# The first attention's lead-in placed in the last group steps, with the padding blocks issued before the store waits

**Trace summary.** How to read it: one execution, slowest core, us unless ns; L and a number is a source line. 1 busy time by engine, 2 the same in 40 slices (tenths; PEclk the granted TensorE clock), 3 DMA queues, 4 the chain that set the end, 5 groups by cost and what they waited for, 6 DMA issues and landing times.

```text
span 1288.7 us, 34563 instructions
## 1 busy us (share of the span) xinstructions
PE 1024.2 (79%) x11974; PEld 625.1 (49%) x11974; DVE 825.1 (64%) x2168; ACT 697.3 (54%) x1395; POOL 613.6 (48%) x886
## 2 busy tenths in 40 slices
PE   3378768877778734999988888889889889889877
PEld 1255455545555422888854444444444444444433
DVE  4566665565575542555577778777767777778760
ACT  4166655565476212444436666656656566566654
POOL 3124554455445363222246556656656556566621
PEclk9597886788797665999978999989988898899987
DMA  4217432233323138777711111111111111111110
GB/s 121 82 36 108 67 58 43 41 58 61 45 41 55 30 42 165 208 226 221 212 51 27 35 43 37 30 38 35 31 38 35 28 42 31 32 42 36 28 32 25
DMA packets 135626, 84.30 MB, mean 65 GB/s; under 512 B 39936, under 2 KB 122752, under 8 KB 135552
## 3 DMA queue, kind: packets, MB, share of 16 engines
q1 hardware_dynamic: 124160, 55.98, 18.3%
q0 software_dynamic: 11392, 27.35, 10.1%
HBM read 49.02 MB, written 33.73 MB: 64 GB/s over the span
## 4 chain that ended last, share of the span: by engine, by line
PE 56%; issue 13%; DVE 12%; ACT 8%; another core or an unknown queue 6%; POOL 2%; DMA 2%; SPq 1%; DVEq 0%; ACTq 0%; POOLq 0%
PE bank L666 49%; DVE rowmin L1138 6%; PE bank L704 2%; PE bank L948 1%; ACT rows L1628 1%; ACT gxb L1613 1%; ACT prob L1542 1%; PE bank L787 1%; ACT Vexp L1586 1%; DVE QKT L1129 1%; PE bank L862 1%; DMA places<-spots 1%; PE bank L760 1%; ACT hnT L1557 1%
## 5 line engine op out<-in xcount | busy, mean ns | idle before, releaser
L1138 DVE TENSOR_REDUCE rowmin<-bank 128x2 f32<-128x512 f32 x512 | 330.6, 685 | 134.3 <-PE bank L666 92.5
L1542 ACT ACTIVATE prob<-bank 128x512 f32<-128x512 f32 x512 | 292.0, 603 | 186.1 <-PE bank L666 134.0
L666 PE MATMUL bank<-QKT 32*128 32x256 f16 x2048 | 201.6, 291 | 75.7 <-DVE rowmin L1138 54.2
L666 PEld LDWEIGHTS bank<-QKT 32*128 32x128 f16 x2048 | 70.0, 96 | 206.8 <-DVE rowmin L1138 93.3
L666 PE MATMUL bank<-prob,V 128*25 128x256 f32 x2048 | 149.0, 412 | 0.3 <-ACT prob L1542 0.3
L592 POOL DMA_INDIRECT xa<-expert_out,place x128 | 125.4, 980 | 46.6 <-issue 31.0
L552 POOL DMA_INDIRECT token_rows<-rows,spots x128 | 126.0, 984 | 42.1 <-issue 34.0
L500 POOL TENSOR_TENSOR sq<-feat 128x512 f32<-128x512 f32 x32 | 33.3, 1042 | 168.0 <-ACT feat L1513 168.0
L1687 ACT ACTIVATE hmid<-bank,wrow,up_scale 128x512 f32<-128x512 f32 x80 | 58.1, 774 | 90.7 <-PE bank L666 90.7
L1183 DVE TENSOR_REDUCE smax<-bank 128x16 f32<-128x512 f32 x64 | 43.8, 685 | 83.3 <-PE bank L666 43.7
L606 POOL DMA_DIRECT2D expert_out<-y x40 | 30.3, 757 | 118.0 <-DVE y L1419 114.5
(11 more groups left out here) (222 smaller groups left out, 2105.5 us busy)
## 6 DMA issues: line engine op xcount, KB each, us to landing
xrow<-token_rows SPq DMA_DIRECT2D x40, 258.0 KB, 3.3
wrow<-weight_rows SPq DMA_DIRECT2D x40, 257.0 KB, 3.4
expert_out<-y POOLq DMA_DIRECT2D x40, 256.0 KB, 3.0
token_rows<-xrow SPq DMA_DIRECT2D x16, 258.0 KB
xg<-in_L_attn_x SPq DMA_DIRECT2D x64, 64.0 KB
x_in<-in_L_attn_x SPq DMA_DIRECT2D x32, 128.0 KB
xa<-in_L_attn_x SPq DMA_DIRECT2D x64, 64.0 KB
out_base<-acc SPq DMA_DIRECT2D x64, 64.0 KB
```

The lines of the kernel that those rows point to most:

```text
L666: return pe.matmul(o, l, r, start=start, stop=stop, skip_group_check=True)
L1138: dve.tensor_reduce(rowmin[h // 8][:, :, h % TILE_ROWS, h // TILE_ROWS % HALF], row_scores[i % 3][:].rearrange("p (s t) -> p s t", s=ST), ...
L1542: act.activation(prob[:, h % 8].rearrange("p t s -> p (t s)"), col_scores[h % 2][:], ACT.Exp, scale=exp_register).then_inc(s_exp, 1)
```

**Timings so far.**

- median of 3 runs: 1301.34 us (1281.92 to 1305.17)
- time of the profiled execution: 1290.37 us
- span of the profiled execution: 1288.7 us
- TensorE matmul busy: 1024.2 us (79%)
- VectorE busy: 825.1 us (64%)
- ScalarE busy: 697.3 us (54%)
- GpSimd busy: 613.6 us (48%)
- mean granted TensorE clock: 0.852 of full speed
- group steps: from the start to about 470 us
- between the last router choice and the first block's matmul: 470 to 505 us
- the 40 blocks of the experts: 505 to about 649 us
- attention over the positions: about 649 us to the end

**Task.**

```python
xn = layernorm(x)                            # (32, 256, 128)
# branch 1: attention over the 256 positions of a batch, 16 heads of 8 features
qc, kc = q - mean(q), k - mean(k)
scores = qc @ kc.T / D + var(q) * var(k) / D
a1 = softmax(scores) @ v @ Wo
# branch 2: attention over the 32 batches at one position (causal), then a mixture of experts
x1 = xn + causal_attention(layernorm(xn) * ln1_w + ln1_b) @ out_proj_w.T + out_proj_b
hn2 = layernorm(x1) * ln2_w + ln2_b
top2 of softmax(hn2 @ router_w.T)            # 8 experts, 2 per token
a2 = x1 + sum over the 2 experts of gate * (gelu(hn2 @ w1[e]) @ w2[e])
out = x + a1 + a2
```

**Modification.**

`first_steps` is gone. Its parts are put into the group steps 14 to 16 (`GROUPS - 2` to `GROUPS`) of each engine: batch 0's statistics, normalised x, transposes, projection and features in step 14, batch 1's and batch 0's stacked transposes in steps 15 and 16, and the first four row scores of batch 0 behind them; VectorE takes their maxima after the block table. Batches 0 and 1 use two PSUM banks (`x_bank`) that are free then. x of batch 1 is loaded with the weights at the start. GpSimd's features of batch 1 run behind the last group step. On the SyncE queue the waits for the landing of `out_base` and `places` now stand behind the issue of the 40 blocks' loads, so that the pads wait only for the lists' ends (`s_ending`).

```diff
--- before.py
+++ after.py
@@ -85,15 +85,6 @@
     if not isinstance(b, int):
         return (True,) * 5
     return tuple(0 <= b + d < NB for d in range(-1, 4))
-
-
-def first_steps(step, before={}):
-
-
-    for b in range(-3, -1):
-        if b in before:
-            before[b]()
-        step(b, b % 2)
 def rest_steps(eng, step):
@@ -454,6 +445,10 @@
         s_y = sem("s_y")
         s_yd = [sem(f"s_yd{k}") for k in range(YBUFS)]
+        def x_bank(n):
+
+            return {0: misc[0], 1: bank[3]}[n] if isinstance(n, int) and n < 2 else misc[1]
+
         block = ctx.enter_context(nc.Block())
         @block.gpsimd
@@ -565,11 +560,17 @@
                 pool.sem_clear(s_pool)
                 if isinstance(g, int) and g == -1:
                     attention_scales()
+                if isinstance(g, int) and g == GROUPS - 2:
+                    scale_x(0)
                 if tail:
                     scales2(g)
...
                 if late:
                     scatter(g - 1, 1 - p, 1)
+                if isinstance(g, int) and g == GROUPS - 2:
+                    features_stack(0, 0)
+                if isinstance(g, int) and g == GROUPS - 1:
+                    scale_x(1)
                 if ahead:
                     scales(g + 3)
                 if tail:
@@ -654,7 +655,7 @@
                     pool.wait_ge(s_vones, q + 1)
             run_groups(pool, group_step)
-            first_steps(step)
+            features_stack(1, 1)
             store_blocks()
             rest_steps(pool, step)
@@ -671,16 +672,18 @@
             def xn_transposes(n, p):
                 pe.wait_ge(s_xn, n + 1)
                 if isinstance(n, int) and n == 0:
-                    pe.wait_ge(s_spot, GROUPS)
+                    pe.wait_ge(s_vexp, GROUPS)
+                if isinstance(n, int) and n == 1:
+                    pe.wait_ge(s_sdiff[3], GROUPS)
                 for st in range(ST):
-                    ins = pe.transpose(misc[1][:, st * P:(st + 1) * P], xn[:, st, :], ident[:])
+                    ins = pe.transpose(x_bank(n)[:, st * P:(st + 1) * P], xn[:, st, :], ident[:])
                 ins.then_inc(s_xt_ps, 1)
...
                 if isinstance(n, int) and n == 0:
                     pe.wait_ge(s_wqk, 1)
-                out = misc[1][:].rearrange("p (a s e) -> p s a e", a=2, s=ST)
+                out = x_bank(n)[:].rearrange("p (a s e) -> p s a e", a=2, s=ST)
                 for st in range(ST):
                     ins = mm(out[:, st], xnT[p][:, st * P:(st + 1) * P], wqk[:].rearrange("p a h d -> p a (h d)"))
                 ins.then_inc(s_qk_ps, 1)
@@ -695,8 +698,7 @@
                 if k == 0:
                     pe.wait_ge(s_stack, n + 1)
                     if isinstance(n, int) and n == 0:
-                        pe.wait_ge(s_vexp, GROUPS)
-                        pe.wait_ge(s_zeroed, 2)
+                        pe.wait_ge(s_zeroed, 1)
                 for a in range(2):
                     for g in range(HALF):
                         for st in range(ST):
@@ -910,6 +912,10 @@
                 if tail:
                     causal_out(g)
                     keep_warm(4)
+                if isinstance(g, int) and g == GROUPS - 2:
+                    xn_transposes(0, 0)
+                if isinstance(g, int) and g == GROUPS - 1:
+                    stack_transposes(0, 0, 0)
                 if norm:
                     hn_transposes(g + 2)
                 if tail:
@@ -919,6 +925,16 @@
                 if tail:
                     keep_warm(4)
                     h2_transposes(g, p)
+                if isinstance(g, int) and g == GROUPS - 2:
+                    project_qk(0, 0)
+                if isinstance(g, int) and g == GROUPS - 1:
+                    xn_transposes(1, 1)
+                if isinstance(g, int) and g == GROUPS:
+                    project_qk(1, 1)
+                    for i in range(LEAD):
+                        row_ready(0, i)
+                        for st in range(ST):
+                            row_pass(0, 0, i, st)
                 if isinstance(g, int) and g == -1:
                     expert_setup()
@@ -973,6 +989,8 @@
             def blocks():
+                pe.wait_ge(s_spot, GROUPS)
+                pe.wait_ge(s_zeroed, 2)
                 pe.wait_ge(s_half[0], 1)
                 pe.wait_ge(s_feat, 2)
                 pe.wait_ge(s_max, 4)
@@ -1287,8 +1304,12 @@
                 if late:
                     make_x1(g - 1, 1 - p)
                     x1_statistics(g - 1)
+                if isinstance(g, int) and g == GROUPS:
+                    half_out(0, 0, 0)
                 if tail:
                     score_maxima(g, 2)
+                if isinstance(g, int) and GROUPS - 2 <= g < GROUPS:
+                    x_statistics(g + 2 - GROUPS, g % 2)
                 if norm:
                     group_statistics(g + 2, p)
                 if tail:
@@ -1470,13 +1491,12 @@
                 ins.then_inc(s_zeroed, 1)
                 dve.wait_ge(s_zeroed, 1)
-            def clear_pv():
-                dve.memset(pv_bank[:], 0.0).then_inc(s_zeroed, 1)
-
             zero()
             run_groups(dve, group_step)
             block_table()
-            first_steps(step, {-3: clear_pv})
+            for i in range(LEAD):
+                take_max(0, i)
+            dve.memset(pv_bank[:], 0.0).then_inc(s_zeroed, 1)
             blocks()
             rest_steps(dve, step)
@@ -1504,14 +1524,14 @@
                 act.wait_ge(s_xt_ps, n + 1)
                 if positive(n - 1):
                     act.wait_ge(s_v_ps, n - 1)
-                act.copy(xnT[p][:], misc[1][:, 0:NS]).then_inc(s_xt, 1)
+                act.copy(xnT[p][:], x_bank(n)[:, 0:NS]).then_inc(s_xt, 1)
             def features(n):
...
                     act.wait_ge(s_stack, n)
                 act.copy(feat[:].rearrange(flat)[:, :, 0:D],
-                         misc[1][:].rearrange("p (g d) -> p g d", d=D)).then_inc(s_feat, 1)
+                         x_bank(n)[:].rearrange("p (g d) -> p g d", d=D)).then_inc(s_feat, 1)
             def merged_out(b):
                 act.wait_ge(s_oa_ps, b + 1)
@@ -1650,6 +1670,8 @@
                 late, tail, head, norm, ahead = group_present(g)
                 if late:
                     second_rows(g - 1, 1 - p)
+                if isinstance(g, int) and g == GROUPS:
+                    features(1)
                 if norm:
                     centred_rows(g + 2, p)
                 if tail:
@@ -1662,8 +1684,14 @@
                     hn_out(g + 2)
                 if head:
                     causal_exp(g + 1, 1)
+                if isinstance(g, int) and g == GROUPS - 2:
+                    normalise_x(0, 0)
                 if tail:
                     normalise_x1(g, p)
+                if isinstance(g, int) and g == GROUPS - 2:
+                    x_out(0, 0)
+                if isinstance(g, int) and g == GROUPS - 1:
+                    normalise_x(1, 1)
                 if norm:
                     take_q(g + 2)
                 if head:
@@ -1672,6 +1700,10 @@
                     h2_out(g)
                 if head:
                     causal_exp(g + 1, 3)
+                if isinstance(g, int) and g == GROUPS - 2:
+                    features(0)
+                if isinstance(g, int) and g == GROUPS - 1:
+                    x_out(1, 1)
                 if norm:
                     expand_k(g + 2, 0)
                     expand_k(g + 2, 1)
@@ -1833,6 +1864,7 @@
                     row = (8 * u + 2 * j + side) * D
                     sp.dma_start(wo[row:row + D, :], Wo[h * D:(h + 1) * D, :]).then_inc(s_dma_wo, 16)
                 load_x(0, 0)
+                load_x(1, 1)
             def clear_ends():
                 sp.wait_ge(s_blank, 1)
@@ -1884,11 +1916,11 @@
                     store_out(b - 1, 1 - p)
             run_groups(sp, group_step)
+            load_x(2, 0)
+            blocks()
             for p in range(2):
                 sp.wait_ge(s_accd[p], 64 * GROUPS // 2)
                 sp.wait_ge(s_placed[p], 64 * 2 * GROUPS // 2)
-            first_steps(step)
-            blocks()
             rest_steps(sp, step)
             for p in range(2):
```

**After the run.** Run time went up by 0.78%.

| | before | after |
|---|---|---|
| median, first comparison (20 runs each) | 1298.97 us | 1306.84 us (1294.55 to 1319.66) |
| ratio after to before, first comparison | | 1.0078, interval 1.0044 to 1.0113 |
| ratio, second comparison (12 runs after, 35 before) | | 1.0000, interval 0.9948 to 1.0051 |
| span of the profiled execution | 1288.7 us | 1293.1 us |
| last group step, from one `spots` to the next | 18.4 us | 24.6 us |

`spots` are the places in the experts' lists that VectorE works out last in each group step; times "behind the last `spots`" are counted from the end of that instruction. The ratios compare the runs that lie within 1.5% of each kernel's fastest, while the medians are over all runs.

What follows compares the result with a forecast made beforehand. Between the last router choice and first expert block it took the SyncE queue's chain, no engine, as the limit. Terms -10.7 + 2 + 2 = -6.7 us from the 1301.3 us median gave about 1294 us, range 1279 to 1304 us.

Steps and rivals of the forecast that it cites:

- I charge 2 us over the three steps: Group steps 14 to 16: the moved lead-in hides in gaps, but not wholly, and adds 2 us.
- strongest counter-case: Group steps 14 to 16: each 3 to 4 us longer, pads gain nothing, 1305 us; no separate chance given.
- the 2 us charged to the pads for sharing the DMA engines: Pads' landing: last scatters and places' small packets share the DMA engines, adding 2 us to 15.9 us from first issue.
- the pads start 10.7 us earlier: SyncE queue after the last group's places and one load of x: pads start near 474 us instead of 484.66 us.
- the -6.7 us that the prediction summed: Up to the first expert block: -10.7 us for earlier pads, +2 for DMA sharing, +2 for the lead-in.
- The blocks and the attention behind move as a whole and keep their length: Behind the first block's start: expert blocks and attention shift together, with no change in length.

**Why the prediction was wrong.**

It forecast 1294 us, 7 us less than the 1301.3 us of three runs of the kernel before (the sum gives 1294.6), and the kernel took 1306.84 us, outside its range of 1279 to 1304 us and about 8 us more than the 1298.97 us of the kernel before beside it. The lead-in, in what follows, is the preparation of batches 0 and 1 for the attention over the positions; the pads are the eight blocks of zero rows behind the experts' lists; and `spots` are the list places that end a group step.

**The main cause: one small GpSimd operation stands in the wrong place of an in-order list.** The change puts the scale of batch 1's x, 0.9 us of work on GpSimd, behind four indirect scatters (1.0 us each, 4.8 us from the start of the first to the end of the fourth) in the last group step. ScalarE has its normalisation ahead of the router's activation and waits for it. From GpSimd's bias of x1 to the logits it takes 11.0 us in every trace with this order (10.98, 10.97, 10.99 us) against 4.56 us before, and the last group step grows from 18.4 to 24.6 us. With that scale alone moved ahead of the scatters it is 5.53 us and 18.8 us, and the kernel takes 1283.35 us against 1293.7 us beside it. With batch 0's scale put behind the scatters of its own step as well, that wait appears in the step before the last too (15.3 us from bias to logits), and the ratio to the kernel before is 1.011.

**Two terms of the prediction failed, and the first gives the loss its sign:** "I charge 2 us over the three steps" for the moved lead-in. It looked at the busy time of what is inserted (2.07 us of TensorE, and ScalarE's normalising and copying ahead of the router). It did not ask what that normalising itself waits for, nor follow GpSimd's scale through the order of GpSimd's list. The term measured 6.2 us in the last step alone. The prediction's strongest counter-case named the right kind of cost, the lead-in's own waits. It came near the time with 1305 us, but by luck: its own terms, three steps longer by 3 to 4 us each and no gain of the pads, add up to 1310 to 1313 us. What is measured is one step 6.2 us longer, and pads that gain a little.

**The other term is the 2 us charged to the pads for sharing the DMA engines: the mechanism was right, the size was not.** The prediction had the pads start 10.7 us earlier, and they started 9.9 us earlier (5.2 us behind the last `spots` instead of 15.1). From the first issue to the end of their last packet the pads took 22.7 us instead of 15.3, 7.4 us more where 2 us were charged. Of these, 2.1 us lie ahead of the pads' first packet: the load of batch 2's x stands ahead of them in the queue, and its packets took 193 ns on average, against 41 ns with SyncE's waits for `out_base` and `places` put back ahead of it. How much of the 7.4 us that load makes up and how much the scatters, no run separates. The scatters suffer too, their last packet ended 19.4 us behind the last `spots` instead of 13.2, and a packet of the pads took 68 ns on average instead of 56. So of 9.9 us only 2.4 were left at the first block (33.5 against 35.9 us). With those waits put back and the lead-in still moved, the pads took 15.0 us and the first block started 34.1 us behind the last `spots`: there the early issue is worth 0.7 us. In the kernel before with the pads alone issued early, 9.9 us earlier, the first block came 3.3 us sooner. The queue's wait for the places had cost little, since it had let the scatters drain.

The Trainium skill states, in "DMA: Bandwidth & Descriptors", section "Issuing engines are not separate DMA queues", that DMAs started by SyncE and by GpSimd run on the same 16 engines and interleave; by that rule, starting one earlier does not add bandwidth. The trace agrees: a DMA share of 0.80 at 49 GB/s from 470 to 480 us, with transfers of both in flight, and pads that took half as long again.

**The sum** up to the first block is then +6.2 - 2.4 = +3.8 us, against the -6.7 us that the prediction summed. Of the 10.5 us between them 4.2 are the lead-in's, and 6.3 are the pads', which were to gain 8.7 us.

**"The blocks and the attention behind move as a whole and keep their length"** held for the work, not for the time of one execution. The 40 blocks took 147.0 us before and 149.2 us after, but 147.1 us when the changed kernel was traced again, at granted clocks of 0.98, 0.96 and 0.98. The attention is the same program in every kernel here; windows from the first to the last copy of `oT` (a batch's attention output), of the kernel before, then of the changed kernel, of the changed kernel traced again, of the changed kernel with batch 1's scale ahead of the scatters, and of the kernel before with the pads alone issued early:

```profile
687.20:1281.30 594.10, 506.17 (x5346) 267.32 (x5342) 425.71 (x877) 367.92 (x789) 342.21 (x522) 0.91 0.13 35
```

```profile
684.80:1284.70 599.90, 514.49 (x5346) 271.28 (x5342) 428.42 (x877) 367.16 (x789) 342.31 (x523) 0.89 0.13 34
```

```profile
687.10:1280.30 593.20, 507.09 (x5346) 267.04 (x5342) 429.39 (x877) 367.91 (x789) 342.30 (x524) 0.90 0.13 35
```

```profile
676.40:1264.80 588.40, 498.83 (x5346) 264.36 (x5342) 427.40 (x877) 367.55 (x788) 341.08 (x522) 0.92 0.13 35
```

```profile
675.20:1277.50 602.30, 516.55 (x5346) 271.90 (x5342) 426.94 (x878) 367.48 (x789) 342.10 (x522) 0.88 0.13 34
```

The length follows the granted clock (the length is the second number of a line, the clock the third from the end), from 588.4 us at 0.92 to 602.3 us at 0.88; the fastest and the slowest are both faster in total than the kernel before by their medians. So a difference of 6 us between two single traces of this stage says nothing about the change.

**What stays open.** The rows account for +3.8 us. The two comparisons gave +10 us (interval +6 to +15) and 0 (-7 to +7), weighted about +7. Moving the scale was worth 10 us by the medians and 4.4 us by the means, where the rows show 5.8. Part of such differences goes with the clock. Over 35 runs of the kernel before, a mean granted clock higher by 0.01 went with about 8 us less. The changed kernel had 0.848 on average in its first 20 runs and 0.853 in the 12 later ones, which by that slope is an estimated 4 us of the 12 us between their means. Whether the order of the last steps itself acts on the clock behind them is not shown.

Nor is it shown what the lead-in costs in the two steps ahead of the last. Together they took 55.3 us in the kernel before and 47.9 us in that kernel with the pads alone issued early, though their group steps are the same, at granted clocks of 0.69 and 0.89. The three traces with the lead-in moved and the late scale in the last step alone have 53.9 to 54.5 us, inside that spread.

**What to carry to other kernels.**

When work is moved into the gaps of a pipeline, follow each moved operation through its engine's list: what stands ahead of it there, who waits for it, and what that waiter has next. Here 0.9 us of GpSimd cost 6 us, because it stood behind four scatters and ahead of the router. And a wait taken away in front of a transfer is worth only what the DMA engines have free: 8.5 us of earlier start came out as 0.7 us in the changed kernel, and 9.9 us as 3.3 us in the kernel before. Where the runs of a kernel spread by 1 to 2%, compare local chains, which repeat to a few tenths of a microsecond, before believing a stage's total.

**What was not expected of the hardware.**

The TensorE clock as granted moves between two levels only (1.2 and 2.4 GHz; the records have 0.50 and 1.00), and the same instructions of the attention got a mean of 0.88 in one execution and 0.92 in another, and took 602.3 and 588.4 us. That spread of 13.9 us is over twice the 6.2 us that the change cost in the last group step. The issue of a pad on the SyncE queue is not a fixed cost either: eight took 8.95 us with the last scatters drained and 15.32 us among them.
